# Second attention: who turns the exponentials to half precision, ScalarE alone or ScalarE and VectorE in turn

### What is the reference?

```python
x = x + attn_a(layernorm(x), ...)
x = x + ffn(layernorm(x), ...)
x = x + attn_b(layernorm(x), b_w_qkv, b_b_qkv)      # here
x = x + ffn(layernorm(x), ...)

# attn_b: B, S, D = 4, 512, 256; 16 heads of 16
q, k, v = split((x @ w_qkv.T + b_qkv).reshape(B, S, 16, 48))
q, k = rope(q), rope(k)
scores = where(causal, q @ k.T / sqrt(16), lowest)
out = softmax(scores) @ v
```

### What was edited?

VectorE gets a new function that computes the high half of a head. ScalarE keeps heads 0, 1 and the even ones; VectorE does 3, 5, ..., 13 at the end of its step for that head, after the maxima of head n + 5, and head 15 after the last chunk-out that comes before the shared low halves. The signal is split in two, one for even heads and one for odd ones.

```diff
@@ GpSimd
-                        pool.wait_ge(s["b_phi_ready"], n + 1)
+                        pool.wait_ge(s["b_phi_odd" if n % 2 else "b_phi_ready"], n // 2 + 1)
@@ ScalarE
-                        nc.scalar.copy(ph[n % PR], pt[n % PR]).then_inc(s["b_phi_ready"], 1)
+                        nc.scalar.copy(ph[n % PR], pt[n % PR]).then_inc(
+                            s["b_phi_odd" if n % 2 else "b_phi_ready"], 1)
...
                         probabilities(n)
-                        probabilities_hi(n)
+                        if n % 2 == 0:
+                            probabilities_hi(n)
@@ VectorE
+                    def probabilities_odd(n):
+
+                        dve.wait_ge(s["b_exp_ready"], n + 1)
+                        dve.wait_ge(s["b_av_done"], n - PR + 1)
+                        nc.vector.tensor_copy(ph[n % PR], pt[n % PR]).then_inc(s["b_phi_odd"], 1)
...
                     for n in range(2, NH - 2):
                         if n % 2 == 0:
                             max_lo(n // 2 + 1)
                         if n + AHEAD < NH:
                             maxima(n + AHEAD)
+                        if n % 2:
+                            probabilities_odd(n)
                     rows_out(0)
                     rows_out(1)
                     for n in range(NH - SHARED, NH):
                         mine = slice(1, 2)
-                        dve.wait_ge(s["b_phi_ready"], n + 1)
+                        if n == NH - 1:
+                            probabilities_odd(n)
+                        dve.wait_ge(s["b_phi_odd" if n % 2 else "b_phi_ready"], n // 2 + 1)
                         dve.wait_ge(s["b_av_done"], n - PR + 1)
```

More of the change, by code:

```diff
@@ L107 @@
 b_v_ready b_v_out b_vhi_ready b_vlo_ready b_qk_ready b_max_taken b_max_t_ready b_max_hi b_max_lo
-b_max_in0 b_max_in1 b_kq_ready b_exp_ready b_phi_ready b_plo_ready b_plo_shared b_av_done
+b_max_in0 b_max_in1 b_kq_ready b_exp_ready b_phi_ready b_phi_odd b_plo_ready b_plo_shared b_av_done
 exp_table_asked b_pads_set
```

### What does the profiler show before the change?

The page is one execution under the profiler, slowest core; times in us unless marked ns, Lnnn a source line. Parts: engine busy times, 40 slices in busy tenths (PEclk is TensorE's granted clock), DMA queues, the critical chain, the costliest instruction groups (busy, mean ns, idle before and its releaser), DMA issues. The chain is left out here.

```text
span 247.8 us, 4200 instructions; the slowest of 8 cores (243.6 to 247.8 us)
## 1 busy us (share of the span) xinstructions
PE 206.7 (83%) x1599; PEld 146.9 (59%) x1599; DVE 179.2 (72%) x381; ACT 95.6 (39%) x154; POOL 36.5 (15%) x40
## 2 busy tenths in 40 slices
PE   8489999886004999999989997799899766999993
PEld 3179999875001745646555662356577542888882
DVE  3759989988967799999999645678767663244242
ACT  2316101033032364545366422143689953223330
POOL 3400000000001100000000002132499851000000
PEclk9959999999555799999999999999999957899999
DMA  6756950000452300000000000003600000000001
GB/s 131 231 153 203 229 129 18 0 0 3 51 106 94 132 0 3 1 0 3 0 0 1 3 0 9 0 27 113 148 5 3 6 1 0 3 0 3 0 0 45
DMA packets 17291, 11.49 MB, mean 46 GB/s; under 512 B 9571, under 2 KB 14835, under 8 KB 17267
## 3 DMA queue, kind: packets, MB, share of 16 engines
q1 hardware_dynamic: 12566, 10.63, 15.7%
q10 hardware_dynamic: 4704, 0.58, 1.6%
HBM read 9.81 MB, written 1.38 MB: 45 GB/s over the span
## 5 line engine op out<-in xcount | busy, mean ns | idle before, releaser
L1008 PE MATMUL banks<-row_memory,w_hi 128*128 128x256 f16 (+1 forms) x264 | 56.5, 324 | 0.0
L261 PE MATMUL banks<-w_hi 128*128 128x512 f16 x73 | 23.8, 464 | 22.3 <-PEq L911 18.1
L1034 PE MATMUL banks<-w_hi,arena 128*128 128x256 f16 x192 | 35.1, 273 | 1.5 <-DVE arena L1085 1.4
L1008 PEld LDWEIGHTS banks<-row_memory,w_hi 128*128 128x128 f16 x264 | 26.2, 99 | 14.1 <-ACT row_memory L961 0.9
L1085 DVE TENSOR_TENSOR arena<-arena 128x512 f16<-128x512 f32 x24 | 16.5, 688 | 22.0 <-ACT arena L975 22.0
L1008 PE MATMUL banks<-row_memory,w_lo 128*128 128x256 f16 (+1 forms) x132 | 32.1, 325 | 0.0
L261 PEld LDWEIGHTS banks<-w_hi 128*128 128x128 f16 x73 | 7.9, 113 | 32.7 <-issue 27.9
L968 ACT ACTIVATE arena<-banks,c_ge 128x512 f32<-128x512 f32 x24 | 16.3, 680 | 28.1 <-PE banks L1008 28.1
L397 ACT ACTIVATE w_hi<-wf 128x1024 f16<-128x1024 f32 x12 | 12.7, 1057 | 31.9 <-DVE wf L378 22.7
L670 PE MATMUL banks<-arena,con 128*128 128x128 f32 x200 | 24.2, 276 | 1.0 <-DVE arena L423 1.0
L249 POOL TENSOR_TENSOR rstd<-veps,half_neg 128x2 f32<-128x2 f32 (+1 forms) x4 | 3.3, 829 | 143.9 <-DVE veps L242 143.9
(11 more groups left out here) (176 smaller groups left out, 326.7 us busy)
## 6 DMA issues: line engine op xcount, KB each, us to landing
arena<-in_b_qkv_t SPq DMA_DIRECT2D x1, 1280.0 KB, 5.6
arena<-in_gate_scale_t SPq DMA_DIRECT2D x4, 256.0 KB
arena<-in_up_scale_t SPq DMA_DIRECT2D x4, 256.0 KB
arena<-in_down_scale_t SPq DMA_DIRECT2D x4, 256.0 KB
row_memory<-in_x SPq DMA_DIRECT2D x4, 128.0 KB, 3.4
con<-in_consts SPq DMA_DIRECT2D x1, 512.0 KB, 16.0
row_memory<-in_x_rows SPq DMA_DIRECT2D x1, 512.0 KB, 13.1
xna<-scratch SPq DMA_DIRECT2D x4, 128.0 KB
```

Source lines behind the costliest of these rows:

```text
L261: nc.tensor.matmul(o, w_hi[0][:, F - P:F], w_hi[0][:, F - ROWS:F], start=True, stop=True)
L1008: ins = nc.tensor.matmul(o[:, g * rows:(g + 1) * rows][:, cols], w[:, c:c + P], xx[:, kt, cols], start=n == 0, stop=n == 3 * KT - 1)
L1034: ins = nc.tensor.matmul(down_tile(j), v[i % R][:, g * rows + j * P:g * rows + (j + 1) * P], w[:, c:c + D], start=False, stop=end and v is ...
```

### How long did it take before?

| what | before |
|---|---|
| time, median of 3 runs | 251.48 us (249.29 to 251.51) |
| the profiled execution's own time | 249.59 us |
| its span | 247.8 us |
| busy over the span: TensorE, VectorE, ScalarE, GpSimd | 206.7, 179.2, 95.6, 36.5 us |
| busy in the 8 us from 182 to 190: TensorE, VectorE, ScalarE, GpSimd | 8.00, 5.98, 7.50, 7.33 us |
| exponentials of a head, ScalarE (L1327) | 703 ns |
| high half of a head, ScalarE (L1334) | 725 ns |
| low half of a head, GpSimd (L1291) | 1401 ns, the last three heads 963 ns |
| both maxima of a head, VectorE (L1551) | 692 + 415 ns mean, 1.02 us together |
| exponentials of heads 13, 14, 15 begin | 197.19, 198.57, 200.29 us |
| last low half, VectorE (L1603) begins | 201.79 us |

### What was predicted before the run?

The prediction took GpSimd, ScalarE and TensorE to share the stage's limit, about 3.0 us for two heads. It summed 251.5 + 1.5 + 2.2, less a few tenths for the lighter ScalarE, to 254.9 us, range 251.7 to 258.0.

### Did it help?

Run time went up by 0.85%.

| what | before | after |
|---|---|---|
| time, median of 10 runs each | 251.25 us | 253.41 us |
| ratio after to before | | 1.0085 (95% interval 1.0046 to 1.0123) |
| the profiled execution's own time | 249.59 us | 254.29 us |
| span of its slowest core | 247.8 us (core 4) | 251.9 us (core 6) |
| busy in the span: TensorE, VectorE, ScalarE, GpSimd | 206.7, 179.2, 95.6, 36.5 us | 208.5, 182.7, 91.3, 36.3 us |

A forecast was written before the change was run, and what follows sets the result against it.

The forecast's parts named there:

- Both costs: On VectorE: its conflict with GpSimd over SBUF, about +1.5 us, and its order of work, some +2.2 us.
- the one at the end: VectorE's queue at the stage's end: head 13's conversion ahead of the first two chunk-outs, some +2.2 us.
- The loop's term: VectorE's conversions cannot overlap GpSimd's low halves: about +1.5 us over five or six pairs.
- 2.78 + 0.5 = 3.3 us instead of 3.0: Time per pair: GpSimd's 2.78 us busy plus some 0.5 us of VectorE conversion, if the two cannot overlap.
- a few tenths: Taken off the sum of the two costs for the lighter ScalarE.
- the gain: Taking one 0.72 us conversion from ScalarE wins at most GpSimd's 0.2 to 0.3 us gaps per pair, about 1.5 us.
- The strongest way to the other side: Conversion fits VectorE's idle time without holding GpSimd, head 13's exponentials come a microsecond earlier: 250.3 us; no own chance.

### Why was the prediction right, and where its sizes were off?

The forecast was 254.9 us (251.7 to 258.0), slower by over 1% most likely. The kernel before takes 251.25 us and the changed one 253.41: slower, in the range, but by 0.85%, so in the class "within 1%" that had been given 0.22. Both costs that it named are there. The one in the loop was sized too large; the one at the end had the right size by itself, but the two overlap.

**The main cause is the order on VectorE at the end of the stage.** The prediction said that head 13's conversion (the computing of its high half) would now stand ahead of the first two chunk-outs and that the end would come 2.2 us later. From the exponentials of head 13 to the row statistics, in what is called the end here, the stage takes 9.74 us instead of 7.89, +1.85 of the +2.47 us of the whole stage (means over eight cores, as all lengths of parts here). With only heads 13 and 15 converted on VectorE this part took 10.07 us, +2.18, with head 15 alone 7.91 us; so head 13's conversion is the one. With heads 13 and 15 on VectorE and the first chunk-out moved ahead of the conversion it took 8.51 us, so that the place of one call is 1.56 of the 2.18 us. VectorE takes its instructions in order: in the changed kernel it idled 2.33 us on the slowest core for head 13's exponentials, while the chunk-out stood behind them; moved ahead, the chunk-out ran in that time without waiting for an input. In the changed kernel itself that move gave back 0.92 us (8.82 instead of 9.74). The path came out nearly as told: the prediction had the first shared low half at 202.3 us and the last near 204, and counted from head 13's exponentials, which began at 197.19 us before the change, they came at 202.4 and 203.8.

**In the loop, a conversion and a low half do not overlap.** This was argued from one addition that took 0.36 us with GpSimd idle and 0.83 us with GpSimd busy, and the conversions show it plainly. On core 6 of the changed kernel GpSimd's low halves end at 191.60, 194.79 and 197.97 us, and the conversions that VectorE had begun at 191.09, 194.27 and 196.85 end at 191.95, 195.13 and 198.32: 0.34 to 0.35 us after GpSimd each time, whatever their start. GpSimd, whose next low half needs the conversion, starts again at 192.03, 195.22 and 198.40, 0.08 us after each conversion. Where GpSimd was idle the same conversion took 0.49 us. By the Trainium skill, SBUF — State Buffer, section "SBUF: two separate sides", a two-port VectorE instruction and a GpSimd instruction exclude each other for their whole length; these rows agree, except that 0.34 to 0.35 us is left after GpSimd's end and not the whole 0.49. By the Trainium skill, VectorE: DVE Perf Modes, section "The perf-mode tier table", a float32 copy within SBUF runs two elements per cycle. With the fixed part of 151 cycles and the 0.96 GHz that the same page of the Trainium skill gives for float32 additions, section "The TRN2 errata — SBUF-src ops pay a fixed extra latency per instruction", an estimate is (320 + 151) / 0.96 = 491 ns, and the trace has 0.49 us.

**The loop's term was too large: 1.5 us forecast, 0.67 us measured.** The loop is the stage from the exponentials of head 2 to those of head 13. The step that was mis-sized is "2.78 + 0.5 = 3.3 us instead of 3.0", the time of GpSimd for two heads. On the slowest core it measured 3.19 us (2.76 + 0.43), against 2.98 and 3.09 before. Part of a conversion is over by GpSimd's recorded end, so only 0.35 + 0.08 us lies between the low halves; and that replaced a gap of 0.2 to 0.3 us that was there before. So the price is 0.1 to 0.2 us per pair, not 0.3: over the five pairs from head 3's low half to head 13's, GpSimd's mean period is 3.23 us after and 3.08 before. The lag also comes late: from the exponentials of head 4 to those of head 8 the stage takes 6.08 us after and 6.04 before. With only heads 3, 5, 7, 9 and 11 on VectorE the loop took the same 17.57 us as in the changed kernel, against 16.90 before, and with only heads 13 and 15 there 16.83, so this term is shown to be these conversions'.

**The two terms do not simply add.** The loop's conversions alone lengthened the loop by 0.67 and the end by 0.59 us, 1.26 together; heads 13 and 15 alone changed them by -0.07 and +2.18, 2.11 together. That would be 3.37 us, and the changed kernel has 2.52 (0.67 + 1.85). The prediction added 1.5 and 2.2 and took off "a few tenths": it overstated the loop and left out what the loop's conversions do to the end (+0.59 us), and it had no term for the 0.85 us by which the two together cost less than each alone.

**What the lighter ScalarE gave: nothing that shows.** The prediction put the gain at 1.5 us at most. In the stretch of 8 us that begins 7.15 us after the first exponentials ScalarE was busy 7.50 us before and 5.64 us after, and VectorE 5.98 and 7.26 us. TensorE was busy all 8.00 us in both, and GpSimd, busy 7.33 us before and 6.68 after, now waits for the conversions: its time for two heads went from about 3.0 to 3.19 us. The strongest way to the other side (the conversion slips into VectorE's idle time, 250.3 us) did not happen, since in the loop GpSimd left almost no time in which VectorE could convert alone. That ScalarE's freed time is worth nothing is read from these rows; only for head 15 does a run show it (7.91 against 7.89 us).

**What stays open.** Of the 1.85 us at the end, moving the first chunk-out gave back 0.92 us in the changed kernel, where it gave back 1.56 us without the conversions of the loop. The rest is a mixture of head 13's conversion waiting for GpSimd (0.86 us on the slowest core, 1.17 to 1.25 on the other seven, instead of 0.49), the second chunk-out behind it, GpSimd's late low halves meeting VectorE's multiplications and additions, and head 14's exponentials. These begin 2.06 us after head 13's instead of 1.59. Their column scores begin 0.32 us later, waiting on every core for the transfer of the maxima, before the change on four of eight: with the loop's conversions on VectorE it lands 2.24 to 2.29 us after its issue instead of 1.62. Bringing the low half of these maxima forward did not bring their transfer forward (issued 1.24 us ahead of head 13's exponentials against 1.32), and the end became longer (9.14 against 8.82 us), so this share is not measured. TensorE's granted clock also falls in the end of both kernels, from 1.00 (2.4 GHz) to 0.50 (1.2 GHz): on the slowest core before the change it is 0.67 on the mean from 198.6 to 200.3 us, after it 0.75 from 198.4 to 200.1 us, behind 2.3 us in which TensorE was busy for 1.4. From their first matmul to the exponentials head 14's column scores take 0.61 or 0.62 us on cores where the clock is still full and mostly 0.94 us where it is half, on the mean 0.71 us before and 0.86 after; what this adds to the +1.85 us was not divided off. The stage's +2.47 us and the +2.16 us of the runs agree within the interval of the ratio (+1.2 to +3.1 us).

### What carries over to other kernels?

Before an operation is moved to an engine with idle time, write down what stands behind it in that engine's queue: an operation that waits for a late input also holds back everything after it. Here that was the larger cost: +2.18 us for heads 13 and 15 alone, of which moving one call gave back 1.56, against +1.26 us for the five conversions of the loop. A relieved engine gives nothing when another is as full; a conversion taken from a busy ScalarE to a VectorE that shares memory access with a busy GpSimd lengthened GpSimd's period instead, from 3.08 to 3.23 us. Where the total moves by less than a per cent and its noise is as large, measure the parts that the change can reach from start to start on every core of one profile: for the loop and the end eight cores agreed within 0.2 to 0.4 us of their mean, where ten runs left an interval of 1.9 us. A part that it cannot reach, here the start, shows how large a chance difference is (0.3 us between two kernels). And look whether a moved instruction did move what was waited for: a low half computed 0.28 us earlier left its transfer where it was.

### What did the hardware show that was not expected?

The profile's duration of a VectorE instruction contains the time for which GpSimd keeps it out: the same 128x640 conversion reads 0.49 us alone and 0.64, 0.86 and 1.47 us beside GpSimd. After GpSimd's recorded end the conversion needs 0.34 to 0.35 us, not 0.49, and a 192-column addition 0.21 us, not 0.36 (it ended at 199.83, GpSimd at 199.62, before the change). So starting early while blocked was worth about 0.15 us for each of these instructions. Whether the first part of the instruction runs while it is kept out or GpSimd lets go before its recorded end, the rows can't tell apart.

The exclusion works between back-to-back GpSimd instructions too. In the run with the loop's conversions alone the multiplication and the addition of a chunk-out next to three low halves in one stretch took 0.67 and 1.44 us instead of 0.38 and 0.36, each ending 0.22 us after one of the low halves.

The small transfer of the maxima, issued from SyncE, took longer from issue to landing in every run that had the loop's conversions on VectorE: 2.24 to 2.36 us on the mean of the cores for the last one, against 1.59 to 1.62 us in every run without them. No run shows why.
